# Layer 3 self attention of a four-layer network: two heads to a 32-row tile, reciprocals by logarithm and exponential, PSUM banks handed on one by one

**Trace summary.** How to read it: one execution, slowest core, us unless ns; L and a number is a source line. 1 busy time by engine, 2 the same in 40 slices (tenths; PEclk the granted TensorE clock), 3 DMA queues, 4 the chain that set the end, 5 groups by cost and what they waited for, 6 DMA issues and landing times. The chain is left out here.

```text
span 1753.5 us, 31896 instructions
## 1 busy us (share of the span) xinstructions
PE 1448.7 (83%) x12394; PEld 1092.4 (62%) x12394; DVE 837.8 (48%) x1819; ACT 632.8 (36%) x1675; POOL 147.9 (8%) x167
## 2 busy tenths in 40 slices
PE   7997999897698999869994499279829777899797
PEld 6775668664375687759993266167715565678642
DVE  4656457645454376400003654300035995357665
ACT  3443236432474365224441244112215333136410
POOL 2000100000010100211112000210050000300000
PEclk9999999988757899889997699579959886999889
DMA  5001220001002300569951100524030000430100
GB/s 185 1 1 39 50 43 3 21 25 45 1 1 51 70 3 3 188 234 346 344 189 29 31 1 1 215 96 169 19 92 1 1 1 1 127 56 3 59 1 19
DMA packets 43435, 121.29 MB, mean 69 GB/s; under 512 B 11423, under 2 KB 27932, under 8 KB 37776
## 3 DMA queue, kind: packets, MB, share of 16 engines
q1 hardware_dynamic: 30480, 60.08, 11.5%
q0 software_dynamic: 8256, 55.02, 9.4%
q10 hardware_dynamic: 4560, 4.26, 0.7%
HBM read 96.94 MB, written 11.00 MB: 62 GB/s over the span
## 5 line engine op out<-in xcount | busy, mean ns | idle before, releaser
L692 PE MATMUL wide<-early_kt,early_q 32*100 32x361 f32 x512 | 108.5, 513 | 1.5 <-issue 0.9
L2148 ACT ACTIVATE l1f_hidden<-wide,l1f_pack 128x128 f32<-128x128 f32 x160 | 58.8, 368 | 79.8 <-PE wide L2100 70.2
L2242 DVE TENSOR_TENSOR l1f_out<-summed,l1f_pack 128x256 f32<-128x256 f32 x20 | 8.5, 425 | 145.2 <-PE summed L2108 145.2
L2100 PEld LDWEIGHTS wide<-l1f_rt,l1f_pack 128*128 128x128 f32 x640 | 76.4, 196 | 1.9 <-issue 0.9
L2100 PE MATMUL wide<-l1f_rt,l1f_pack 128*128 128x128 f32 x640 | 76.6, 279 | 0.6 <-ACT l1f_rt L2138 0.6
L2108 PE MATMUL summed<-l1f_pack,l1f_hidden 128*128 128x256 f32 x320 | 72.4, 379 | 0.0
L1064 DVE TENSOR_REDUCE l0x_mx<-wide 100x2 f32<-100x722 f32 x64 | 57.8, 908 | 16.7 <-PE wide L692 16.5
L1064 DVE TENSOR_REDUCE l1x_mx<-wide 100x2 f32<-100x722 f32 x64 | 57.9, 908 | 13.8 <-PE wide L692 13.5
L1064 DVE TENSOR_REDUCE l3x_mx<-wide 100x2 f32<-100x722 f32 x64 | 57.8, 907 | 12.6 <-PE wide L692 12.6
L2108 PEld LDWEIGHTS summed<-l1f_pack,l1f_hidden 128*128 128x128 f32 x320 | 59.2, 190 | 7.2
L3054 PE MATMUL wide<-l3f_we,l3f_xt 128*100 128x512 f32 x128 | 59.4, 619 | 1.1 <-DVE l3f_acc L3122 1.1
(11 more groups left out here) (599 smaller groups left out, 3454.3 us busy)
## 6 DMA issues: line engine op xcount, KB each, us to landing
l2f_w<-l2f_w_dram SPq DMA_DIRECT2D x16, 1024.0 KB
ctxt<-ctxt_dram SPq DMA_DIRECT2D x4, 1083.0 KB, 17.9
l1f_sorted_x<-l1f_zeros SPq DMA_DIRECT2D x4, 640.0 KB, 11.2
l1f_rows<-l1f_sorted_x SPq DMA_DIRECT2D x20, 128.0 KB
l1f_sorted_y<-l1f_out ACTq DMA_DIRECT2D x20, 128.0 KB
l0f_w<-l0f_w_dram SPq DMA_DIRECT2D x18, 128.0 KB
l1f_shared<-l1f_shared_dram SPq DMA_DIRECT2D x1, 2180.0 KB
l3f_we<-l3f_we_dram SPq DMA_DIRECT2D x1, 2048.0 KB
```

The lines of the kernel that those rows point to most:

```text
L692: pe.matmul(wide[0:S, i, 0:SKV], q4[R * i:R * (i + 1), g % 2, b, g // 2, :], kt[R * i:R * (i + 1), g % 2, b, g // 2, 0:SKV], start=True, s ...
L2100: last = pe.matmul(wide[:, f % 4, 0:P], w1_of(w, k, f), rt[:, n % 2, k, :], start=k == 0, stop=k == KC - 1)
L2148: act.activation(hidden[:, f, 0:P], wide[:, f % 4, 0:P], ACT.Gelu, bias=b1_of(pack[:, n % SLOTS, :], f)).then_inc(sem["h_ready"], 1)
```

**Starting point.**

- time, median of 3 runs: 1745.86 us (1743.37 to 1752.28)
- time of the profiled execution: 1755.29 us
- its span: 1753.5 us, 31896 instructions
- PE busy: 1448.7 us (83%)
- DVE busy: 837.8 us (48%)
- ACT busy: 632.8 us (36%)
- first and last `l3a_rnorm` reciprocal start: 1359.4 and 1451.3 us
- first `l3a_xn` start, last output matmul start: 1303.7 and 1496.8 us

**Reference program.**

```python
x = x + _L3_attn_ref(_layernorm(x, axis=-1), L3_attn_q_c, L3_attn_beta, ...)

h, dh = 16, 16                                   # 16 heads of 16 features, 64 codes
q, k, v = proj(Wq, bq), proj(Wk, bk), proj(Wv, bv)
qc = q_c.reshape(c_len, h, dh).transpose(1, 0, 2)
cw = jnp.einsum('hcd,bhsd->bhcs', qc, k)
cw = jnp.exp(cw - jnp.max(cw, axis=-1, keepdims=True))
norm = jnp.cumsum(cw, axis=-1)
kv = jnp.concatenate([k, v], axis=-1)
kv_c = jnp.cumsum(cw[..., None] * kv[:, :, None, :, :], axis=3) / norm[..., None]
k_c, v_c = (kv_c[..., :dh], kv_c[..., dh:])
q = q / (jnp.sqrt(jnp.float32(dh)) * jnp.exp(beta)[None, :, None, None])
sw = jax.nn.softmax(jnp.einsum('bhsd,bhcsd->bhsc', q, k_c), axis=-1)
o = jnp.einsum('bhsc,bhcsd->bhsd', sw, v_c)
return o @ Wo.T + bo
```

**Change tried.** Two heads now share a row tile of 32 instead of one padded head: the k and q projections have two groups of 128 rows instead of four, v is laid out for two heads, the output projection has two chunks instead of four, and q is kept twice, each copy with the other head's rows at zero, so that one score matmul of 256 columns serves two heads. The reciprocal of the norms, one VectorE instruction per block, becomes three ScalarE instructions per block: a logarithm of each half, read from one PSUM bank, and an exponential with scale -1 of both. The norm matmuls are issued half by half, one bank of `summed` being theirs alone and the other the weighing's. The shares are signalled in two pairs of banks, and the scores wait bank by bank. In VectorE's order the masking of the shares moves from the head of the next-but-one step to the end of its own. The copies of v go to ScalarE, with v's bias added at the output of the weighing; every second copy of x goes to VectorE; the order of the front part is changed, and the shifts are done two at a time.

```diff
-    order = [("x", a, 0) for a in range(T // 2)] + [("k", 0, g) for g in range(G)]
-    for g in range(G):
-        order += [("a", 0, 2 * g), ("a", 0, 2 * g + 1), ("k", 1, g)]
-    for g in range(G):
-        order += [("a", 1, 2 * g), ("a", 1, 2 * g + 1), ("q", 0, g)]
-    order += [("q", 1, g) for g in range(G)] + [("v", n, 0) for n in range(NB)]
-    order += [("c", n, i) for n in range(NB) for i in range(2)]
+    order = [("x", a, 0) for a in range(T // 2)] + [("k", 0, 0), ("k", 0, 1)] + [("a", 0, j) for j in range(4)]
+    order += [("k", 1, 0), ("k", 1, 1)] + [("a", 0, j) for j in range(4, 8)] + [("q", 0, 0), ("q", 0, 1)]
+    order += [("a", 1, j) for j in range(4)] + [("q", 1, 0), ("q", 1, 1), ("v", 0, 0), ("v", 1, 0)] + [("a", 1, j) for j in range(4, 8)]
+    order += [("c", n, i) for n in range(3) for i in range(2)] + [("v", n, 0) for n in range(2, NB)]
+    order += [("c", n, i) for n in range(3, NB) for i in range(2)]
...
+        def copy_x(engine, what):
+            u = unit[what]
+            out = xt[:].rearrange("p k (s t) -> p k t s", t=T)[:, :, 2 * what[1]:2 * what[1] + 2, :]
+            got = ring[u % RING][:, 0:2 * KC * S].rearrange("p (k c s) -> p k c s", k=KC, c=2)
+            wait_written(engine, what)
+            if what[1] % 2 == 0:
+                engine.activation(out, got, ACT.Copy).then_inc(unit_free[u % RING], 1)
+            else:
+                engine.tensor_copy(out, got).then_inc(unit_free[u % RING], 1)
...
                     elif kind == "a":
-                        wait_read(pe, ("k", n, i // 2))
-                        half = slice(i % 2 * 2 * R, (i % 2 + 1) * 2 * R)
+                        wait_read(pe, ("k", n, i // G))
+                        rows = slice(R * (i % G), R * (i % G + 1))
                         t0, t1 = HALVES[n]
-                        last = pe.matmul(out[:, 0:t1 - t0], qc[half, i // 2, :], kt[half, i // 2, t0:t1], start=True, stop=True)
+                        last = pe.matmul(out[:, 0:t1 - t0], qc[rows, i // G, :], kt[rows, i // G, t0:t1], start=True, stop=True)
...
                 def score(n):
                     rows = rows_of(n)
-                    if n >= 3:
-                        pe.wait_ge(sem["share_ready"], G * (n - 2))
-                    for g in range(G):
+                    for g in range(KC):
                         for i in range(G):
-                            last = pe.matmul(wide[0:rows, i, g * P:g * P + rows], kt[R * i:R * (i + 1), g, tokens_of(n)],
-                                             qt[R * i:R * (i + 1), g, tokens_of(n)], start=True, stop=True)
+                            if g == 0 and n >= 3:
+                                pe.wait_ge(sem["share_ready"], G * (n - 3) + i + 1)
+                            last = pe.matmul(wide[0:rows, i, g * 2 * P:(g + 1) * 2 * P].rearrange("p (r t) -> p r t", r=2)[:, :, 0:rows],
+                                             kt[R * i:R * (i + 1), g, tokens_of(n)], qt[R * i:R * (i + 1), g, :, tokens_of(n)], start=True, stop=True)
                     last.then_inc(sem["s_psum"], 1)
 
-                def norm(n):
+                def norm(n, half):
                     rows = rows_of(n)
-                    if n >= 3:
-                        pe.wait_ge(sem["ot_ready"], n - 2)
-                    if n >= 1:
-                        pe.wait_ge(sem["rnorm_ready"], n)
-                    for half in range(2):
-                        last = pe.matmul(summed[0:rows, half, :], mask[0:rows, 0:rows], cw[0:rows, n, half * HC // 2:(half + 1) * HC // 2],
-                                         start=True, stop=True)
-                    last.then_inc(sem["n_psum"], 1)
+                    if n + half > 0:
+                        pe.wait_ge(sem["n_taken"], 2 * n + half)
+                    pe.matmul(summed[0:rows, 1, :], mask[0:rows, 0:rows], cw[0:rows, n, half * HC // 2:(half + 1) * HC // 2],
+                              start=True, stop=True).then_inc(sem["n_psum"], 1)
 
                 def logits(n):
                     rows = rows_of(n)
                     if n >= 2:
                         pe.wait_ge(sem["ext_ready"], n - 1)
-                    for h in range(H):
-                        if h < G:
-                            pe.wait_ge(sem["kept_ready"], G * n + h + 1)
-                        last = pe.matmul(turned[0:rows, h // 8, h % 8 * C:(h % 8 + 1) * C], kept[0:rows, n % 2, h % G, h // G, 0:rows],
-                                         cw[0:rows, n, h * C:(h + 1) * C], start=True, stop=True)
+                    for i in range(G):
+                        pe.wait_ge(sem["kept_ready"], G * n + i + 1)
+                        for q in range(G):
+                            h = 2 * (q // 2 * G + i) + q % 2
+                            last = pe.matmul(turned[0:rows, h // 8, h % 8 * C:(h % 8 + 1) * C], kept[0:rows, n % 2, i, q, 0:rows],
+                                             cw[0:rows, n, h * C:(h + 1) * C], start=True, stop=True)
                     last.then_inc(sem["l_psum"], 1)
...
-                        pe.wait_ge(sem["kept_ready"], G * (n + 3))
-                    for j in range(CHUNKS):
-                        for r in range(2):
-                            h = 2 * j + r
-                            last = pe.matmul(wide[0:rows, h % G, h // G * P:h // G * P + rows], cwt[r * C:(r + 1) * C, j, tokens_of(n)],
-                                             ext[r * C:(r + 1) * C, j, 0:rows], start=True, stop=True)
-                    last.then_inc(sem["share_psum"], 1)
+                    for a in (0, 2):
+                        if n + 2 < NB:
+                            pe.wait_ge(sem["kept_ready"], G * (n + 2) + a + 2)
+                        elif n >= 1:
+                            pe.wait_ge(sem["share_ready"], G * (n - 1) + a + 2)
+                        for i in range(G):
+                            for r in range(2):
+                                last = pe.matmul(wide[0:rows, a + r, i * P:i * P + rows], cwt[r * C:(r + 1) * C, 2 * a + i, tokens_of(n)],
+                                                 ext[r * C:(r + 1) * C, 2 * a + i, 0:rows], start=True, stop=True)
+                        last.then_inc(sem["share_psum"], 1)
 
                 def weigh(n):
                     rows = rows_of(n)
                     pe.wait_ge(sem["share_ready"], G * (n + 1))
-                    if n + 2 < NB:
-                        pe.wait_ge(sem["rnorm_ready"], n + 3)
                     if n >= 1:
                         pe.wait_ge(sem["ot_ready"], n)
-                    for g in range(G):
-                        for i in range(G):
-                            last = pe.matmul(summed[R * i:R * (i + 1), 0, g * P:g * P + rows], v[0:rows, n, G * g + i, :], share[0:rows, i, g, 0:rows],
-                                             start=True, stop=True)
+                    for g in range(KC):
+                        for r in range(2):
+                            for i in range(G):
+                                last = pe.matmul(summed[R * i:R * (i + 1), 0, g * P:g * P + rows], v[0:rows, n, G * g + i, r * R:(r + 1) * R],
+                                                 share[0:rows, 2 * g + r, i, 0:rows], start=r == 0, stop=r == 1)
                     last.then_inc(sem["o_psum"], 1)
...
                 score(0)
                 pe.wait_ge(sem["mask_loaded"], 16)
-                norm(0)
+                norm(0, 0)
+                norm(0, 1)
+                norm(1, 0)
                 for n in range(NB + 2):
                     if n < NB:
                         logits(n)
-                    if 2 <= n:
+                    if n >= 2:
                         weigh(n - 2)
                     if n + 1 < NB:
+                        norm(n + 1, 1)
                         score(n + 1)
-                        norm(n + 1)
                     if 1 <= n <= NB:
                         turn(n - 1)
+                    if n + 2 < NB:
+                        norm(n + 2, 0)
+                    if 1 <= n <= NB:
                         shares(n - 1)
                 pe.wait_ge(sem["wo_loaded"], 16)
                 pe.wait_ge(sem["ot_ready"], NB)
                 for t in range(T):
                     if t >= 4:
                         pe.wait_ge(sem["out_done"], t - 3)
-                    for g in range(G):
+                    for g in range(KC):
                         last = pe.matmul(wide[0:S, t % 4, 0:E], ot[:, g, :].rearrange("p (s t) -> p t s", t=T)[:, t, :], wo[:, g, :],
-                                         start=g == 0, stop=g == G - 1)
+                                         start=g == 0, stop=g == KC - 1)
                     last.then_inc(sem["out_psum"], 1)
...
-                act.preload_act_table(ACT.Exp)
-                act.wait_ge(sem["beta_loaded"], 32)
-                act.activation(qs[:], qs[:], ACT.Exp, scale=-1.0).then_inc(sem["eb_ready"], 1)
```

(175 more changed lines are left out.)

72 lines of the change are left out of this document (26 added, 46 removed).

**Effect.** Faster: a run takes 2.9% less time than it did.

The changed kernel takes 1694.84 us (median of 4 runs, 1692.15 to 1699.62) against 1745.9 us: a ratio of 0.9705, 95% interval 0.9671 to 0.9739, or 51 us less. The profiled execution took 1695.21 us, its span 1693.4 us.

The account below looks back on a forecast made before the run. TensorE was taken to bound the front and output parts, VectorE the loop until the reciprocal left, then TensorE. Gains of 24 (loop), 9 (front) and 8 us (output) sum to 41 from 1746: 1705 us, range 1693 to 1719.

Parts of the forecast that it names:

- The step of the prediction that has VectorE as the limit of the old loop: Loop over the blocks: VectorE is busy 31.2 of 32 us, TensorE 23.2; the reciprocal takes 6.55 of 16.7 us per block.
- The claim that without the reciprocal the loop goes at TensorE's pace: Loop: VectorE keeps 10.2 us per block, ScalarE about 9 to 10, TensorE 11.6, so TensorE with small gaps sets the period.
- The period of the loop: Loop: a block goes from 16.7 us to about 13.3 us, and six periods give 20 us.
- The ends of the loop: Loop: the missing reciprocals ahead of the first block and in the last give about 4 us more.
- The front part: Before the loop, TensorE-bound: sixteen k and q units become eight, saving 12 us of TensorE work, counted as 9 us.
- The output part: After the loop, TensorE busy 16.1 of 18 us: its 64 matmuls are halved, giving 8 us.
- The way to a slower kernel: Softmax chain in the loop: four table swaps per block at 1.28 us, block 22 us, kernel about 1761 us; slower: chance 0.02.

**Why the prediction was right, and where it fell short.**

The forecast was 1705 us (1693 to 1719), the time is 1694.84 us: the right direction and within the range, at its low end, because the gain was 51 us where 41 were forecast: 6.4 us more in the loop, 4.6 more in the front part, 1.0 less in the output part.

**The main cause of the gain is that the reciprocal of the norms leaves VectorE, which set the pace of the loop.** It took 6.55 us of a block's 16.7 us, with VectorE busy for 31.2 of 32 us. With that reciprocal put back on VectorE, ScalarE only copying the norms out of PSUM for it and all else of the change kept, the kernel took 1728.14 us: 33.3 of the 51 us are lost, and the loop (125.2 us) is as long as before (123.6). The step of the prediction that has VectorE as the limit of the old loop held.

**The claim that without the reciprocal the loop goes at TensorE's pace holds only with the banks handed on.** I counted the loop's gain as the reciprocal's alone. With nothing but the logarithm and exponential put into the kernel before, the kernel took 1736.13 us, and the loop gained 14 us of the 30.4. TensorE multiplied both halves of the norm, and ScalarE waited for them and did logarithm and exponential ahead of the copy that the shares wait for; the shares also waited for all four masked banks. Whichever came last, TensorE stood for 2.1 to 2.9 us ahead of the shares in the blocks of the loop's middle. In the changed kernel with the norms and the waits as before, the loop was 11.9 us longer (1709.22 us). With the norms alone as before it was 7.1 us longer in the one trace, with the waits of scores and shares alone 4.4 us. The 4.5 us that are left of the 30.4 are the packed heads and the new order of VectorE's work, which no run parts.

**The period of the loop was mis-sized, and a second error hid part of it.** The forecast was 13.3 us per block: TensorE's 11.6 us of busy time at a clock of 0.91, and gaps of 1.7 us. In the middle of the changed loop a block takes 11.4 to 11.9 us, 11.6 in the mean. Over four such blocks TensorE is busy for 42.96 of 46.44 us at a granted clock of 1.00, so 10.7 us of work and 0.9 us of gaps per block, and the logits matmuls take 276 ns instead of 320. The gaps were taken too long and the clock too low. ScalarE, with 9.1 us of work per block where 9 to 10 were forecast, is not the limit. (The 11.6 us of busy time are half of what a stretch of 32 us held; for a block of 16.7 us it is 12.1.) The second error was to take all six steps of the old loop at 16.7 us, 100 us in sum. The first two were shorter (11.8 and 14.3 us), so the six took 93.2 us. In the changed kernel they take 68.1 us where the forecast has 79.8. So the six steps gave 25.1 us where 20 were counted, though the new ones alone were 11.7 us shorter than forecast; that the two errors partly cancel is luck. The ends of the loop gave another 5.3 us, where 4 were counted.

**The front part: 9 us forecast, 13.6 us measured.** The estimate of 12 us of TensorE work that the halved k and q projections save was good; the cut to 9 us, because of the other engines' work, was not. With each of these projections multiplied twice the front part got 10.9 us longer. The other 2.7 us are what else changed there (order, copies, shifts), tested by no run.

**The output part: 8 us forecast, 7.0 us measured.** With its matmuls doubled it got 6.5 us longer. Its clock was lower than before, 0.79 against 0.88 in the stretches read from the two traces; whether that accounts for the missing 1 us was not tested.

**The way to a slower kernel did not come about.** It was that ScalarE would swap its function table four times per block, between logarithms and exponentials. In ScalarE's order both logarithms of a block stand ahead of the exponentials, with only a copy between, so two tables would have meant two swaps per block (if the copy needs none), and the price was too high as well. The changed kernel has one table load for the sublayer's exponentials and logarithms, as before, beside the two of the square roots in this stretch and the next. The page of the profile has 11 loads at the square roots in both kernels. Groups of ScalarE in the changed kernel from 1290 to 1440 us:

```profile
L100 ACT ACT_TABLE_LOAD x2 | 2.6, 1283 | 52.3 <-PEq L65 52.3
...
L2812 ACT ACT_TABLE_LOAD x1 | 1.3, 1283 | 0.0
```

The Trainium skill, in ScalarE: Activation LUTs, section "Table sets: the hidden batching unit", says that the set `natural_log_exp_and_others` holds both functions, so that a logarithm followed by an exponential needs one load. The trace agrees, with one load of 1283 ns for 21 logarithms and exponentials of norms and 112 exponentials of the softmax.

**What to carry to other kernels.**

When one engine paces a loop, price the slowest instruction on it (a reciprocal of 1024 columns cost more than five multiplications of the same shape) and move it to an engine with room, but then follow the moved work through the order of its new engine: what stands ahead of a copy that another engine waits for can add to that engine's wait (2.24 us ahead of the shares, with the whole logarithm and exponential in front of the copy). A change of hand-over that is worth nothing while another engine is the limit (loop 125.2 against 123.6 us here) can be worth 12 us once that limit is gone, so such parts should be judged together. Size the new period by the busy time at the clock that the new limit will be granted, not at that of the old stretch with its gaps. And read the old loop step by step before multiplying: its first steps can be shorter than its period (11.8 and 14.3 against 16.7 us here).

**What the runs showed of the hardware.**

- VectorE's float32 reciprocal of 128x1024 takes 6.55 us read from PSUM and 6.54 us read from SBUF, a multiplication by a tile of the same shape 1.16 to 1.22 us. The Trainium skill, in VectorE: DVE Perf Modes, section "First, the fixed hardware budget", says that the reciprocal is an iterative division, done with a repeat count of 8. The trace agrees in kind: 5.4 to 5.6 times as long as the multiplication, and no longer from one memory than from the other. A logarithm (two halves of 0.60 us) and an exponential (1.06 us) on ScalarE do it in 2.3 us.
- A wait of TensorE can cost more than its length, but it does not always. In the changed kernel with the norms alone done as before, TensorE stood for 2.24 us ahead of the shares in three blocks running. Behind the second of these waits the granted clock fell to 0.62 and 0.81 in the next two stretches of 3 us, and the 32 share matmuls took 3.58 us; behind the first and the third it stayed at 1.00, and they took 2.06 us. With the waits of scores and shares alone done as before, TensorE stood for 1.54 to 2.05 us ahead of the shares in four blocks at a granted clock of 1.00 throughout.
